# DLRM tower: two of the fourteen gathered tables are picked by matmul instead, with gathers gated on picks and repeated comparisons on VectorE

## The diff under test

Tables 7 and 12 (1,250 rows, ten chunks each) join the picked ones as the third couple (picks 4 and 5), so fourteen tables are picked and twelve gathered, with 48 gathers and three groups of four to turn for each tile. The two added chunks of the couple have a one-hot buffer of their own, `onehot_far`, over the address of the first-layer weights, which are loaded behind pick 5. At ten of its gathers, the last of them the 37th, GpSimd waits for a given number of picks to be done. VectorE repeats thirteen comparisons of the sixth couple into that couple's old one-hot buffer, which nothing reads any more: nine ahead of its first tail turn and four ahead of the second tile's gram. The order of turns, products and layers in the tail is set anew.

```diff
@@ -16,7 +16,10 @@
...
-PICKED = [1, 2, 4, 5, 11, 13, 14, 16, 22, 23, 24, 25]
+SMALL = [1, 2, 4, 5, 11, 13, 14, 16, 22, 23, 24, 25]
+BIG = [7, 12]
+BIG_COUPLES = [2]
+PICKED = SMALL[:4] + BIG + SMALL[4:]
 PICKS = len(PICKED)
 WHOLE = PICKS - 2
 PARTS = [(i, 0, 2) for i in range(WHOLE)] + [(WHOLE, 0, 1), (WHOLE + 1, 0, 1), (WHOLE, 1, 2), (WHOLE + 1, 1, 2)]
@@ -25,9 +28,8 @@
 COUPLES = PICKS // 2
 GATHERED = [f for f in range(TABLES) if f not in PICKED]
 ORDER = PICKED + GATHERED
-PICK_ROWS = 1000
-RPP = BIG_RPP = -(-PICK_ROWS // 128)
-BIG_COUPLES = []
+SMALL_ROWS, BIG_ROWS = 1000, 1250
+RPP, BIG_RPP = -(-SMALL_ROWS // 128), -(-BIG_ROWS // 128)
 RAWS = 3
 WARM_UP, LATE_WARM_UP = [128, 128, 128, 128, 64], [128] * 6
 NARROW = (0, 1)
@@ -76,9 +78,9 @@
     return i if leads(i) else i - 1
 
 
-AFTER_PICK = {2: [(0, 0)], 3: [(0, 1)], 4: [(0, 2)], 5: [(0, 3)], 6: [(1, 0)], 8: [(1, 1)], 9: [(1, 2)]}
-TAIL_TURNS = [(1, 3), (2, 0), ("z", 0), (2, 1), (2, 2), (2, 3), ("z", 1), (3, 0), (3, 1), ("z", 2), (3, 2), (3, 3),
-              ("z", 3)]
+AFTER_PICK = {2: [(0, 0)], 3: [(0, 1)], 5: [(0, 2)], 6: [(1, 0)], 7: [(1, 1)], 9: [(1, 2)], 10: [(2, 0)]}
+TAIL_TURNS = [(2, 1), (2, 2), ("z", 0), (3, 0), (3, 1), ("z", 1), (3, 2), ("z", 2), ("z", 3)]
+PICKS_AHEAD = {6: 1, 10: 2, 14: 3, 16: 4, 20: 5, 22: 6, 26: 7, 28: 8, 32: 10, 36: 11}
 TURN_ORDER = [rows for i in range(PICKS) for rows in AFTER_PICK.get(i, [])] + TAIL_TURNS
 PLACE = {what: n for n, what in enumerate(TURN_ORDER)}
 BY_ACT = [n < len(TURN_ORDER) - len(TAIL_TURNS) for n in range(len(TURN_ORDER))]
@@ -101,13 +103,13 @@
 
         ids_all = sb("ids_all", [128, TILES, TABLES], i32)
         ids_wide = [sb(f"ids_wide{i}", [128, 2, BATCH], i32) for i in range(2)]
-        row_int = sb("row_int", [128, RPP], i32)
-        row_of = sb("row_of", [128, RPP])
-        minus_row = sb("minus_row", [128, RPP])
+        row_int = sb("row_int", [128, RPP + BIG_RPP], i32)
+        row_of = sb("row_of", [128, RPP + BIG_RPP])
+        minus_row = sb("minus_row", [128, RPP + BIG_RPP])
         distance = sb("distance", [128, 2, BATCH])
-        table_raw = [sb(f"table_raw{i}", [128, RPP, DIM]) for i in range(RAWS)]
-        table_hi = [sb(f"table_hi{i}", [128, RPP, DIM], f32r) for i in range(2)]
-        table_lo = [sb(f"table_lo{i}", [128, RPP, DIM], f32r) for i in range(2)]
+        table_raw = [sb(f"table_raw{i}", [128, BIG_RPP, DIM]) for i in range(RAWS)]
+        table_hi = [sb(f"table_hi{i}", [128, BIG_RPP, DIM], f32r) for i in range(2)]
+        table_lo = [sb(f"table_lo{i}", [128, BIG_RPP, DIM], f32r) for i in range(2)]
         onehot = [sb(f"onehot{i}", [128, RPP, 2, BATCH], f32r) for i in range(2)]
         bottom_t = sb("bottom_t", [128, BATCH])
         rows = [sb(f"rows{i}", [128, FEATURES - FIRST_G, DIM]) for i in range(2)]
@@ -117,6 +119,8 @@
         bands = [sb(f"bands{i}", [128, CHUNKS, CHUNK_ROWS]) for i in range(2)]
         pairs = [sb(f"pairs{i}", [128, CHUNKS, TILE]) for i in range(2)]
         ident = sb("ident", [128, 128])
+        with nc.sbuf_tensor("onehot_far", [128, BIG_RPP - RPP, 2, BATCH], f32r) as onehot_far:
+            pass
         w1_sb = sb("w1_sb", [128, CHUNKS + 1, HID1])
         w2_sb = sb("w2_sb", [128, HID1 // 128, HID2])
         b2_sb = sb("b2_sb", [128, HID2 // 128])
@@ -137,12 +141,17 @@
         pick_ps = mlp_ps
 
         def first_row(i):
-            return 0
+            return RPP if rpp(i) > RPP else 0
 
         def compared(i, c):
+
+
+
 
             if i in NARROW:
                 return onehot[i // 2 % 2][:, c, i % 2, :]
+            if c >= RPP:
+                return onehot_far[:, c - RPP, :, :]
             return onehot[i // 2 % 2][:, c, :, :]
 
         def onehot_of(i, c):
@@ -183,6 +192,7 @@
         picked_done = sem("picked_done")
         picks_ready = sem("picks_ready")
         fills_ready = sem("fills_ready")
+        repeated = sem("repeated")
         warm_ready = sem("warm_ready")
         bottom_ready = sem("bottom_ready")
         turned = sem("turned")
@@ -220,6 +230,7 @@
                     sp.dma_start(ids_wide[1][:], picked_ids[1].partition_broadcast(128)).then_inc(wide_in[1], 16)
                 if i == 5:
                     sp.dma_start(bottom_t[:], bottom_turned).then_inc(bottom_in, 16)
+            sp.wait_ge(picked_done, 2 * BIG_COUPLES[-1] + 2)
             for c in range(CHUNKS + 1):
                 sp.dma_start(w1_sb[:, c, :], w1[128 * c:128 * c + 128, :]).then_inc(w1_in, 16)
             sp.dma_start(w2_sb[:], w2.rearrange("(c p) n -> p c n", p=128)).then_inc(mlp_in, 16)
@@ -232,7 +243,10 @@
         @block.gpsimd
         def _(pool):
 
-            nc.gpsimd.iota(row_int[:], pattern=[[1, RPP]], base=0, channel_multiplier=RPP).then_inc(row_int_ready, 1)
+            nc.gpsimd.iota(row_int[:, 0:RPP], pattern=[[1, RPP]], base=0, channel_multiplier=RPP
+                           ).then_inc(row_int_ready, 1)
+            nc.gpsimd.iota(row_int[:, RPP:], pattern=[[1, BIG_RPP]], base=0, channel_multiplier=BIG_RPP
+                           ).then_inc(row_int_ready, 1)
 
             nc.gpsimd.memset(ident[:], 0.0).then_inc(ident_zero, 1)
             pool.wait_ge(ident_zero, 1)
@@ -245,6 +259,9 @@
                     if t >= 2:
                         pool.wait_ge(turned, PLACE[(t - 2, g)] + 1)
                     for slot in turn:
+                        n = t * (FEATURES - FIRST_G) + slot - FIRST_G
+                        if n in PICKS_AHEAD:
+                            pool.wait_ge(picked_done, PICKS_AHEAD[n])
                         table = ORDER[slot - 1]
                         nc.gpsimd.indirect_dma_start(
                             out=rows[t % 2][:, slot - FIRST_G, :], out_offset=None, in_=tables[table],
@@ -305,6 +322,18 @@
                 nc.vector.transpose(grams[:, FEATURES - 1:, :], by_second[:, 0:BANDS, :]
                                     ).then_inc(grams_ready, 1)
 
+            def repeat_onehots(begin, end):
+
+                if begin == 0:
+                    dve.wait_ge(picked_done, 2 * COUPLES - 2)
+                old = COUPLES - 2
+                for n in range(begin, end):
+                    if n >= RPP - 1:
+                        dve.wait_ge(repeated, n - RPP + 2)
+                    c = 1 + n % (RPP - 1)
+                    nc.vector.tensor_scalar(onehot[old % 2][:, c, :, :], ids_wide[old % 2][:], row_of[:, c:c + 1], None,
+                                            ALU.is_equal).then_inc(repeated, 1)
+
             nc.vector.memset(h1[:, 0, :], 0.0).then_inc(warm_ready, 1)
             nc.vector.memset(h1[:, 1, :], 1.0).then_inc(ones_ready, 1)
             dve.wait_ge(warm_ready, 1)
@@ -312,7 +341,7 @@
                                   h1[:, 0:1, :].to_broadcast([128, BATCH // DIM, DIM])).then_inc(ones_ready, 1)
             dve.wait_ge(ones_ready, 1)
             nc.vector.tensor_copy(ones, h1[:, 1, :]).then_inc(ones_ready, 1)
-            dve.wait_ge(row_int_ready, 1)
+            dve.wait_ge(row_int_ready, 2)
             nc.vector.tensor_copy(row_of[:], row_int[:]).then_inc(row_of_ready, 1)
             for i in range(2):
                 nc.vector.memset(pairs[i][96:128, :, :], 1.0).then_inc(fills_ready, 1)
@@ -328,21 +357,19 @@
                 if i in CLEARED_AT:
                     nc.vector.memset(prod_ps[CLEARED_AT.index(i)][:], 0.0).then_inc(fills_ready, 1)
             dve.wait_ge(fills_ready, 4)
-            turn_out(PLACE[(1, 3)])
+            repeat_onehots(0, 9)
+            turn_out(PLACE[(2, 1)])
             grams_out(0)
-            turn_out(PLACE[(2, 0)])
+            turn_out(PLACE[(2, 2)])
             turn_out(PLACE[("z", 0)])
-            turn_out(PLACE[(2, 1)])
+            turn_out(PLACE[(3, 0)])
+            repeat_onehots(9, 13)
             grams_out(1)
-            turn_out(PLACE[(2, 2)])
-            turn_out(PLACE[(2, 3)])
+            turn_out(PLACE[(3, 1)])
             turn_out(PLACE[("z", 1)])
             grams_out(2)
-            turn_out(PLACE[(3, 0)])
-            turn_out(PLACE[(3, 1)])
+            turn_out(PLACE[(3, 2)])
             turn_out(PLACE[("z", 2)])
-            turn_out(PLACE[(3, 2)])
-            turn_out(PLACE[(3, 3)])
             grams_out(3)
             turn_out(PLACE[("z", 3)])
 
...
             act.wait_ge(first_spread, 2)
@@ -464,8 +491,8 @@
             h2_out(1, 0)
             y_out(1)
             h1_out(2, 1)
+            bands_out(3)
             h1_out(2, 0)
-            bands_out(3)
             h2_out(2, 1)
             h2_out(2, 0)
             y_out(2)
@@ -508,7 +535,7 @@
                     if i == 0 and n == HALF:
                         pe.wait_ge(lo_ready, 1)
                     last = nc.tensor.matmul(acc(i, begin, end), table_lo[i % 2][:, c, :], onehot_of(i, c)[:, SIDE * begin:SIDE * end],
-                                            start=False, stop=(n == RPP - 1), skip_group_check=True)
```

(40 more changed lines are left out.)

## The program it belongs to

```python
e = jnp.stack([tbl_0[ids[:, 0]], ..., tbl_25[ids[:, 25]]], axis=1)      # (512, 26, 128)
all_emb = jnp.concatenate([r_bottom_output[:, None, :], e], axis=1)     # (512, 27, 128)
gram = jnp.einsum('bfd,bgd->bfg', all_emb, all_emb)
z = gram[:, _TRIU_I, _TRIU_J]                                           # k=1: 351 pairs
h = jnp.concatenate([z, r_bottom_output], axis=1)                       # (512, 479)
h = jnp.maximum(h @ W_top1 + b_top1, 0.0)                               # (512, 512)
h = jnp.maximum(h @ W_top2 + b_top2, 0.0)                               # (512, 256)
y = h @ W_top3                                                          # (512, 1)
```

## Where the time went without the edit

| what | value |
|---|---|
| time, median of 3 runs | 108.29 us (107.69 to 108.44) |
| the profiled execution's own time, and its span | 108.35 us, 106.5 us |
| TensorE matmuls busy | 98.5 us, 92% of the span |
| TensorE weight loads busy (they overlap matmuls) | 84.1 us, 79% |
| VectorE busy | 59.4 us, 56% |
| ScalarE busy | 52.0 us, 49% |
| GpSimd busy | 60.5 us, 57% |
| granted TensorE clock, mean | 1.00 |
| share of the chain that ended last: TensorE, ScalarE, DMA, issue | 67%, 17%, 7%, 5% |
| TensorE busy in 20 to 50 us | 29.6 of 30 us |
| TensorE busy in 50 to 90 us | 38.8 of 40 us |

### Profiler output for the unedited kernel

How to read it: one execution, slowest core, us unless ns; L and a number is a source line. 1 busy time by engine, 2 the same in 40 slices (tenths; PEclk the granted TensorE clock), 3 DMA queues, 4 the chain that set the end, 5 groups by cost and what they waited for, 6 DMA issues and landing times.

```text
span 106.5 us, 3495 instructions
## 1 busy us (share of the span) xinstructions
PE 98.5 (92%) x1548; PEld 84.1 (79%) x1548; DVE 59.4 (56%) x92; ACT 52.0 (49%) x84; POOL 60.5 (57%) x63
## 2 busy tenths in 40 slices
PE   6999995999999999899899999999899999769982
PEld 6997662887888887688898889899589989658970
DVE  6599995699996799999500184092007421052000
ACT  3577999699299399099411040142013321133131
POOL 3087777877777787787777777777776000000000
DMA  2799399597888892499422222212222000000000
GB/s 88 189 307 366 128 272 329 188 376 281 220 328 268 266 318 72 157 318 370 124 49 55 55 57 69 58 49 55 55 49 55 25 0 6 0 6 6 0 0 1
DMA packets 6227, 14.97 MB, mean 140 GB/s; under 512 B 1730, under 2 KB 2242, under 8 KB 6212
## 3 DMA queue, kind: packets, MB, share of 16 engines
q1 hardware_dynamic: 4274, 10.81, 30.1%
q0 software_dynamic: 1792, 3.67, 12.9%
q10 hardware_dynamic: 146, 0.26, 0.7%
HBM read 14.74 MB, written 0.00 MB: 138 GB/s over the span
## 4 chain that ended last, share of the span: by engine, by line
PE 67%; ACT 17%; DMA 7%; issue 5%; SPq 1%; DVE 1%; ACTq 0%; DVEq 0%
PE mlp_ps L510 15%; PE mlp_ps L557 14%; PE prod_ps L539 12%; PE mlp_ps L498 10%; PE mlp_ps L590 7%; DMA table_raw<-in_picked_dram 7%; ACT table_hi L382 5%; ACT distance L363 5%; ACT onehot L370 5%; PE turn_ps L526 5%; PE mlp_ps L597 2%; PE turn_ps L551 2%; DVE table_lo L266 1%; ACT features L261 1%; SPq L208 0%
## 5 line engine op out<-in xcount | busy, mean ns | idle before, releaser
L249 POOL DMA_INDIRECT rows<-in_tbl_dram,ids_all x56 | 59.7, 1066 | 20.5 <-issue 16.5
L281 DVE TENSOR_SCALAR onehot<-ids_wide,row_of 128x1024 fp32r<-128x1024 int32 (+1 forms) x47 | 28.2, 669 | 0.4 <-ACT ids_wide L436 0.4
L498 PE MATMUL mlp_ps<-onehot,table_hi 128*128 128x512 f32 (+1 forms) x112 | 26.6, 376 | 1.3 <-ACT onehot L370 1.1
L510 PE MATMUL mlp_ps<-onehot,table_lo 128*128 128x512 f32 (+1 forms) x112 | 24.9, 364 | 0.7 <-DVE table_lo L266 0.7
L498 PEld LDWEIGHTS mlp_ps<-onehot,table_hi 128*128 128x128 f32 x112 | 18.7, 192 | 5.9 <-ACT onehot L370 2.0
L510 PEld LDWEIGHTS mlp_ps<-onehot,table_lo 128*128 128x128 f32 x112 | 18.9, 188 | 4.8 <-DVE table_lo L266 1.6
L266 DVE TENSOR_TENSOR table_lo<-table_raw,table_hi 128x1024 fp32r<-128x1024 f32 (+1 forms) x13 | 14.5, 1131 | 3.7 <-issue 2.2
L539 PE MATMUL prod_ps<-features 128*27 128x27 f32 x1024 | 13.2, 195 | 1.6 <-issue 1.1
L399 ACT COPY features<-mlp_ps 128x512 f32<-128x512 f32 (+1 forms) x14 | 8.1, 577 | 13.2 <-PE mlp_ps L510 12.3
L303 DVE STREAM_TRANSPOSE grams<-prod_ps 128x832 f32<-128x832 f32 x4 | 4.2, 1050 | 17.9 <-PE prod_ps L539 17.9
L539 PEld LDWEIGHTS prod_ps<-features 128*27 128x27 f32 x1024 | 11.0, 108 | 3.9 <-issue 2.5
(11 more groups left out here) (39 smaller groups left out, 56.0 us busy)
## 6 DMA issues: line engine op xcount, KB each, us to landing
table_raw<-in_picked_dram SPq DMA_DIRECT2D x11, 512.0 KB, 6.4
ids_wide<-in_picked_ids_dram SPq DMA_DIRECT2D x5, 512.0 KB, 4.9
w_sb<-in_W_top_dram SPq DMA_DIRECT2D x4, 256.0 KB, 4.6
rows<-in_tbl_dram,ids_all POOLq DMA_INDIRECT x56, 3.2
w_sb<-in_W_top_dram SPq DMA_DIRECT2D x1, 512.0 KB
table_raw<-in_picked_dram SPq DMA_DIRECT2D x1, 256.0 KB, 2.9
table_raw<-in_picked_dram ACTq DMA_DIRECT2D x1, 256.0 KB, 4.0
ids_wide<-in_picked_ids_dram SPq DMA_DIRECT2D x1, 256.0 KB, 6.3
```

Of the source, the lines that this page charges most:

```text
L249: nc.gpsimd.indirect_dma_start(out=rows[t % 2][:, slot - FIRST_G, :], out_offset=None, in_=tables[table], in_offset=bass.IndirectOffsetOnA ...
L281: nc.vector.tensor_scalar(compared(i, c), ids_of(i), row_of[:, first_row(i) + c:first_row(i) + c + 1], None, ALU.is_equal).then_inc(onehot ...
L498: nc.tensor.matmul(acc(i, begin, end), table_hi[i % 2][:, c, :], onehot_of(i, c)[:, SIDE * begin:SIDE * end], start=(n == 0), stop=False, ...
L510: last = nc.tensor.matmul(acc(i, begin, end), table_lo[i % 2][:, c, :], onehot_of(i, c)[:, SIDE * begin:SIDE * end], start=False, stop=(n ...
```

## Measured

The kernel now needs 7.3% more time.

The changed kernel takes 116.27 us (median of 10 runs, 115.58 to 117.56) against 108.43 us before (10 runs): a ratio of 1.0726, 95% interval 1.0688 to 1.0765. It is slower by 7.8 us; the forecast was 115.6 us. Ratios are taken from executions in the chip's faster state alone, so they can differ slightly from the quotient of two medians.

A forecast was written before the change was run, and what follows sets the result against it. The prediction took TensorE to bound the kernel nearly everywhere the change acts. Its sum was 108.3 + 9.2 (added matmuls) - 0.9 (turns saved) - 1.0 (tail order) = 115.6 us, range 113.2 to 117.5.

The forecast's parts named there:

- TensorE bounds the kernel, and the added picks cost 9.2 us less 0.9 us for eight turns: Picks stage: TensorE busy 29.6 of 30 us; 40 matmuls at 0.231 us add 9.2, eight turns at 0.11 save 0.9.
- VectorE can feed the added couple, "even, at most some tenths lost": Added couple: VectorE's 9.7 us of comparisons and low halves against TensorE's 9.2 us of picks and 0.4 of turns.
- The saved gathers lie off the path: GpSimd's gathers, the last ending ahead of 84 us: the eight saved were given no gain in the sum.
- The new order of the tail gives back 1.0 us: Tail: products of the last tile earlier, a first-layer half covering its gram; -1.0 us, of 1.7 at most.
- strongest way to the other side: Gathers slow TensorE in a form shown as busy; fewer return over 9 us, about 107 us; faster by over 1%: 0.05.
- The thirteen repeats hide: Behind pick 11: VectorE's repeats should hide behind some 8 us of TensorE's halved picks, then products; delaying the first gram would cost.
- the gates on the gathers: GpSimd's waits for picks: a gated gather arriving late at a turn was named as a way to be slower; no size.

## Review

### Why the prediction was right, and which of its steps missed

The main cause of the 7.8 us is TensorE's time for forty more matmuls of 512 columns in a stretch where TensorE was busy 29.6 of 30 us. Put into the kernel before with nothing else changed, on TensorE alone, forty such matmuls made it 8.0 us slower (116.34 against 108.24 us, ratio 1.0743, interval 1.0633 to 1.0853); the whole change costs a ratio of 1.0726. The rest of the change nearly cancels, within the intervals. Cutting the added tables from ten chunks to four, 24 matmuls fewer and less work for the other engines, took 6.0 us off again (110.29 us).

Point by point:

- **TensorE bounds the kernel, and the added picks cost 9.2 us less 0.9 us for eight turns: held in the trace.** The chain of the changed kernel has ten such matmuls in 2.29 us, the eight of before took 1.83 to 1.86, and the stage of the whole picks, from the start to the first matmul of 256 columns, grew by 9.5 us. It holds for added work, less a wait of 0.4 us for a low half that TensorE no longer meets. Taking work off TensorE doesn't always give the same back: with VectorE's load cut and nine of the added matmuls left out, 2.1 us of TensorE's work, the kernel took 116.02 us, no less than with VectorE's load alone cut (115.57). Half of the microseconds were lost to VectorE, which bounds the picks when TensorE is quicker, the rest to a wait for instructions of 1.92 us and a fall of the clock behind it. With 24 matmuls fewer, and the other engines' share of that work gone too, the time did fall by their price and more, 6.0 us against 5.5.
- **VectorE can feed the added couple, "even, at most some tenths lost": right in kind, too small.** TensorE waited 0.66 us for the couple's low half, and the last five matmuls of the high half ahead of it took 1.58 us instead of 1.31: 0.9 us in all. With seven of VectorE's nine comparisons cut short this was gone, the picks ended 1.35 us earlier and the kernel took 115.57 us, 0.7 less (the intervals overlap). It was sized as an average over the couple, while what counts is where the low half stands in VectorE's order: behind nine comparisons.
- **The saved gathers lie off the path: this step failed, by half a microsecond to one.** TensorE doesn't wait for them, but its products for half a tile take 1.6 to 1.9 us while gathers run, and 1.3 us once they have ended. The change ends them at 74.5 us instead of 81.85, so three of the eight halves are slow instead of six. With only the eight gathers left out of the kernel before, the third tile's products fell from 1.78 us for each half to 1.48 and 1.29 at the granted clock of before; the second tile's second layer began 1.0 us earlier, and the kernel gained 0.45 us (ratio 0.9959, interval 0.9918 to 1.0000). The prediction had named this as its strongest way to the other side, in a size (9 us) that it doesn't have.
- **The new order of the tail gives back 1.0 us: near in size, but not for the reason given.** The end, from the second tile's second layer on, is 0.75 us shorter beside its missing turns, and with the old order put back the kernel took 117.05 us, 0.8 more (the intervals overlap). The prediction had a first-layer half cover the gram of the last tile. What differs in the traces are TensorE's waits for its own instructions: 0.29 us in that stretch of the changed kernel, 1.32 with the old order put back, and the stretch 21.9 and 23.0 us long. Without the repeats, in the new order, the wait was 0.80 us and the stretch 22.4. So the order saves what it saves by where such waits fall, and that is in part luck.
- **The thirteen repeats hide: held** (116.58 us without them), and so do the gates on the gathers (116.34 us without them).

The picks stage grew by 9.5 us: 9.2 for the forty matmuls, 0.2 for turns moved there, 0.9 for VectorE's lateness, less 0.4 for the wait that is gone and less 0.4 by which the changed kernel's trace is ahead before the added couple begins. With -1.3 us in the middle and -1.4 us at the end this makes 6.8 us between the two profiled executions; between the medians it is 7.8 us. The last microsecond isn't in these two traces, as the profiled execution of the changed kernel was faster than all ten timed ones. Traces of near relatives of it hint at where it lies: the middle stretch, between the whole picks and the second tile's second layer, 32.4 us in the changed kernel's trace, took 32.7 us without the repeats, 33.1 with the old order of the end and 33.7 without the gates, against 33.7 before. TensorE's waits at two places there were 0.6 and 0.84, 0.73 and 1.11, 0.44 and 1.12 us, instead of 0.41 and 0.84. So the quicker products are in large part given back, and the forecast of 7.3 us came out close because its misses, VectorE's lateness on one side and the quicker products and the waits on the other, nearly cancel. That part of the agreement is luck.

What stays open is by which way a gather slows the products. They are the densest stream of short instructions in the kernel, and matmuls of 128 columns of the first and second layer ran as fast beside gathers as behind them; but no run here separates GpSimd's work, the rows' landing and the supply of TensorE's instructions. It isn't VectorE: its comparisons ran beside a half of products whose first 116 matmuls took 1.19 us.

### What to carry to other kernels

When work moves from an engine with slack to the one that is busy 99% of a stretch, take the price from that engine's rows and expect nearly all of it: here 8.0 of 9.2 us. Check the terms of a sum one by one even when the total is right. Don't expect the same from taking a little work off that engine alone: where two engines are nearly even, and where the tail has waits that end at their own time, a stage that ends 2.4 us earlier can leave the end where it was. Compare the same instruction group in stretches with and without another engine's traffic before calling that traffic free; "busy" hides such a loss.

### What the runs showed of the hardware

- **TensorE waits for its own instructions in the tail.** The "issue" waits sit at fixed places in the stream: behind product 116 of a half tile's 128 in the changed kernel, behind 125 when nine matmuls ahead of them were left out. From 64 to 104 us the changed kernel's trace has ten transfers of instructions, 16 KB each. One begins at 76.46 us, and TensorE goes on at 78.81; with the nine matmuls left out one begins at 74.97 us, and TensorE goes on at 77.42: 2.4 us behind it both times, though the first starts its products 2.5 us later (76.78 against 74.24). The traces of all ten kernels have 26 waits of 0.2 us or more for instructions behind 60 us, and each ends 2.2 to 2.9 us after the start of such a transfer, while the wait itself is anything from 0.22 to 1.92 us long. So the transfer, not the arrival of TensorE, sets when the wait ends; TensorE loses more the earlier it gets there. (That it is this very transfer is inferred from the times.) DMA queues, 64 to 104 us, changed kernel: packets, MB, share:

```profile
q8 instruction: 10, 0.16, 1.6%
```

  The Trainium skill, "Runtime: NRT & Kernel Launch", section "Instruction fetch mechanics", says that instructions come in blocks of 16 KiB and that the cost of crossing one is mostly hidden. The size agrees with the trace. The hiding agrees for seven of the ten transfers; behind the other three TensorE waited 0.41, 0.84 and 0.29 us in the changed kernel, and at one of them 1.92 us with less work ahead.
- **Behind a wait of 1.92 us the clock fell.** The granted clock was 0.53 and 0.62 in the two windows of 2 us behind it, which makes some 3.4 us at the lower level of 1.2 GHz, and the first layer's twelve matmuls took 2.77 us instead of 1.50. The turn behind them took 1.00 us instead of 0.60, so the wait of 1.92 us cost some 1.7 us more behind it. With the wait at 0.84 us in the changed kernel, and at 1.32 us with the old order of the end, the clock behind it stayed at 1.00.
- **The products, matmuls of 27 columns, run slower beside gathers**, 1.6 to 1.9 us against 1.3 for half a tile at the same granted clock. Twelve matmuls of 128 columns took 1.50 us beside gathers and behind them. The Trainium skill, "SBUF — State Buffer", section "SBUF: two separate sides", says that a DMA and a compute operation can't slow each other at the memory. Whether the loss arises at the memory or in the supply of instructions isn't shown here; but that a gather is free for these short matmuls isn't borne out by these runs.
